# Attention with three PSUM banks for exponent products and two for score products, and later places for the turns

## The chip, the cores and the metric

One core of one Trainium2 chip runs the whole program. The metric is device time in microseconds (us), as the median of several runs. The profile is one execution, taken by the hardware profiler.

## The reference, cut to what matters

Six layers follow one another on x of shape (16, 512, 128): a LoRA mixture, causal attention, the LoRA mixture again, an expert layer, a gated linear attention, and the expert layer again. Only the causal attention is touched:

```python
qkv = einsum("bsi,oi->bso", layernorm(x), W_qkv)   # 16 sequences of 512 tokens, 16 heads of width 8
Q, K = rope(Q), rope(K)
scores = Q K^T / sqrt(8), masked to the lower triangle
x = x + (softmax(scores) V) W_o
```

## The kernel before, in words

`attention_stage` handles one sequence after the other (NB = 16), in a body of UNITS = 44 turns. Nothing is scheduled by the hardware's choice: each engine has a list written by hand, and semaphores tie the lists together.

A softmax needs the row maximum ahead of the exponent. So sequence s has its scores taken twice. In the body of sequence s - 1 the *score products* (line 839, by `score_products`) go to a PSUM bank and VectorE takes the row maxima (`row_max`, line 1043). In the body of s the *exponent products* (line 839 again, by `exponent_products`) compute the transposed scores, with the maxima carried in three further rows of the stationary operand, and ScalarE takes the exponential (line 791) into a ring of 22 slots of `probs`. Turn j of a body therefore does unit j of the exponents of s and unit j of the scores of s + 1; the two use opposite halves of the array's rows. Each gets two mask matmuls (line 848). A unit is one tile of one to four heads, 512 or 384 columns in all.

PSUM has eight banks: two for exponents (`ps_exp`, used as j % 2), three for scores (`ps_score`, j % 3), one for the weighed sums (`ps_o`), two for everything else (`ps_a`, `ps_b`). `exponent_free(j)` (line 928) makes TensorE wait until the exponential of unit j - 2 is done; `score_free(j)` (line 856) until the row maximum of unit j - 3 is done.

Other work hangs on turn numbers. E_ names are for TensorE, A_ for ScalarE, V_ for VectorE, and a step stands behind that turn's products, exponential or row maximum (lines 514 to 518). In order of a body:
- `weigh(g)` (line 942) multiplies the exponentials of group g with the values, 32 matmuls: groups 0 to 2 behind turns 14, 24 and 36, group 3 behind turn 43, at the body's end, where it waits for the last exponential.
- E_LAST_O, V_LAST_O: group 3 of the sequence before is copied by ScalarE (`end_of`, line 764, behind exponential 0), transposed (line 886) and normalised (lines 1056, 1058).
- E_MAXIMA, V_MAXIMA: the second half of this sequence's row maxima, split into bf16 parts by GpSimd (`split_maxima`, lines 710 to 716), is transposed (line 879) and copied to SBUF (line 1050), from where SyncE sends it into the operand.
- E_TOKENS, A_TOKENS, E_OUT, V_OUT: the attention's result of the sequence before is transposed (line 894; it waits for both the normalising and the copy of line 1050, since they share a bank), copied (772), projected (900) and added to x (1067).
- moments behind row maximum 1 (lines 1013 to 1018), V_NORM, E_TURN, A_TURN: layer norm of sequence s + 3, transposed (813) and copied (741).
- E_Q, V_Q, E_K, V_K, E_V, A_V: its projections (823, 824, 829) and rotations (1033 and 1035, one in each of two turns).
- GpSimd's `split` (lines 693 to 699): five operations on the rotated Q and five on the rotated K. Behind them in its list stands `split_maxima(0)` for sequence s + 1, on which TensorE's transposes at E_HALF = 29 wait (line 879), and V_HALF_READ = 31 copies the result.

SyncE's list holds, for each sequence, the maxima's second half, the writes of the split Q and K to DRAM, the maxima's first half of the next sequence, and the loads of the operands of s + 3.

Of the kernel before, what the change touches and what calls it, by code (L numbers as in the profile page):

```python
# [11 lines left out]
ACT = mybir.ActivationFunctionType  # L12
# [7 lines left out]
P = 128  # L20
NB, SEQ, D = 16, 512, 128
# [30 lines left out]
class Experts:  # L52
# [3 lines left out]
    RING = 5  # L56
# [426 lines left out]
def attention_stage(nc, m, name, w):  # L483
# [10 lines left out]
    N = SEQ  # L494
# [16 lines left out]
    WIDE = 10  # L511
    width_of = lambda w: (NT - w) * P

    E_MAXIMA, E_LAST_O, E_TOKENS, E_OUT, E_TURN, E_Q, E_K, E_V, E_HALF = 4, 3, 6, 8, 10, 12, 16, 20, 29
    A_TOKENS, A_TURN, A_V = 7, 11, 22
    V_MAXIMA, V_LAST_O, V_NORM, V_OUT, V_Q, V_K, V_HALF_READ = 5, 4, 6, 9, 13, 17, 31
    E_O, A_O, V_O = (21, 30, 41), (16, 26, 38), (23, 32, 43)
    V_W = 32
    with ExitStack() as ctx:
# [72 lines left out]
        out_psum = sem("out_psum")  # L592
        x_done = sem("x_done")

        ps_exp = [m.psum[:, 0, :], m.psum[:, 1, :]]
        ps_score = [m.psum[:, 2, :], m.psum[:, 3, :], m.psum[:, 4, :]]
        ps_o = m.psum[:, 5, :]
        is_first = lambda n: isinstance(n, int) and n == 0
        score_bank = lambda n, j: (ps_score + ps_exp)[j % 5] if is_first(n) else ps_score[j % 3]
        ps_a, ps_b = m.psum[:, 6, :], m.psum[:, 7, :]  # L600
        tiles = lambda bank: bank.rearrange("p (t c) -> p t c", c=P)
        ps_mT = m.psum[:, 6, 0:N // 2].bitcast(BF16)
# [134 lines left out]
        @block.scalar  # L737
        def _(act):
            def turn(count):
                act.wait_ge(xT_psum, count)  # L740
                act.activation(xT[:, :], ps_a, ACT.Copy).then_inc(xT_ready, 1)

            def read_v(count):
                act.wait_ge(v_psum, count)
                act.activation(v_new[:, :, :], tiles(ps_a), ACT.Copy).then_inc(v_read, 1)

            act.activation(junk[:, 2:3], m.half[:, 0:1], ACT.Exp).then_inc(exp_ready, 1)
            act.activation(junk[:, 3:4], m.half[:, 0:1], ACT.Exp).then_inc(exp_ready, 1)
            act.activation(junk[:, 1:2], m.half[:, 0:1], ACT.Exp).then_inc(o_read, 1)
            act.drain()  # L750
            def values(k):
                act.activation(v_aug[k][:, :, :, 0:DH], v_new[:, :, :].rearrange("p t (h d) -> p t h d", d=DH),
                               ACT.Copy).then_inc(v_ready, 1)

            for s in range(2):
                turn(s + 1)
                read_v(s + 1)
                act.drain()
                if s == 0:
                    act.wait_ge(stacks_set[0], 4)  # L760
                    values(0)
            act.wait_ge(stacks_set[1], 4)

            def end_of(s):

                act.wait_ge(pv_done, s * GROUPS + 2)
                act.wait_ge(oT_psum, s * 4 + 1)
                act.activation(oT[:, :], ps_o, ACT.Copy).then_inc(o_read, 1)

            def tokens_of(s):  # L770
                act.wait_ge(o_tokT_psum, s + 1)
                act.activation(o_tokT[:, :], ps_a, ACT.Copy).then_inc(o_tokT_ready, 1)

            with act.Fori(0, BODIES) as i:
                for k in range(2):
                    s = i * 2 + k

                    def read_o(g):
                        act.wait_ge(pv_done, s * GROUPS + (g + 3))
                        act.wait_ge(oT_psum, s * 4 + (g + 2))  # L780
                        act.activation(oT[:, :], ps_o, ACT.Copy).then_inc(o_read, 1)

                    for j in range(UNITS):
                        f, (kt, heads) = j // RING, FILLS[j % RING]
                        n = len(heads) * width_of(kt)
                        act.wait_ge(exp_psum, s * UNITS + (j + 1))
                        if j % RING == 0:
                            act.wait_ge(pv_done, s * GROUPS + (2 * f + 1))
                        if j % RING == WIDE:
                            act.wait_ge(pv_done, s * GROUPS + (2 * f + 2))  # L790
                        act.activation(probs[:, j % RING, 0:n], ps_exp[j % 2][:, 0:n], ACT.Exp,  # L791
                                       scale=SCALE).then_inc(exp_ready, 1)
                        if j == 0:
                            end_of(s)
                        if j == 2:
                            values(1 - k)
                        if j == A_TOKENS:
                            tokens_of(s)
                        if j == A_TURN:
                            turn(s + 3)  # L800
                        if j == A_V:
                            read_v(s + 3)
                        if j in A_O:
                            read_o(A_O.index(j))
            end_of(NB)
            tokens_of(NB)

        @block.tensor
        def _(pe):
# [23 lines left out]
            def products(out, stationary, moving, k, rows, fill, base, tile_of, spread_of):  # L833

                w, heads = fill
                n, r = width_of(w), side_of(heads[0])
                for a, hh in enumerate(heads):
                    at = (base + hh) // 2
                    last = pe.matmul(out[:, a * n:(a + 1) * n], stationary[k][r * ROWS:r * ROWS + rows, at, tile_of(w)],  # L839
                                     moving[k][r * ROWS:r * ROWS + rows, at, spread_of(w)], start=(a == 0), stop=False)  # L840
# [15 lines left out]
            def score_free(n, j):  # L856

                if not is_first(n):
                    pe.wait_ge(max_read, n * UNITS + max(j, min(j + 1, 2)))
                elif j >= 5:  # L860
                    pe.wait_ge(max_read, j - 2)
                if j % RING == 0:
                    pe.wait_ge(stack_in[j // RING], n * (16 * BLOCKS) + 16 * BLOCKS)
# [59 lines left out]
            for s in range(NB):  # L923
                k = s % 2

                def exponent_free(j):

                    pe.wait_ge(exp_ready, s * UNITS + (j + 1))
                    if j % RING == 0:
                        pe.wait_ge(m_in[j // RING], s * 32 + 32)  # L930

                def exponent_products(j):

                    products(ps_exp[j % 2], ks, qs, k, K_ALL, FILLS[j % RING], HALF * (j // RING), own_tile, later)

                def exponent_mask(j, part):

                    last = mask(ps_exp[j % 2], mask_kq, FILLS[j % RING], part, part * ROWS)
                    if part == 1:
                        last.then_inc(exp_psum, 1)  # L940

                def weigh(g):

                    f, of = g // 2, g % 2
                    pe.wait_ge(exp_ready, s * UNITS + (2 + f * RING + G_END[of]))
                    if g == 0:
                        pe.wait_ge(v_ready, s + 1)
                    pe.wait_ge(o_read, s * 4 + (g + 2))
                    for kt in range(NT):
                        n = width_of(kt)  # L950
                        fills = {h: (l, a * n) for l, (w, heads) in enumerate(FILLS) if w == kt
                                 for a, h in enumerate(heads)}
                        for hh in range(4):
                            l, at = fills[4 * of + hh]
                            last = pe.matmul(ps_o[32 * hh:32 * hh + 32, kt * P:N], v_aug[k][:, kt, 4 * g + hh, :],  # L955
                                             probs[:, l, at:at + n], start=(kt == 0),
                                             stop=(kt == NT - 1), tile_position=(0, 32 * hh))
                    last.then_inc(pv_done, 1)

                weigh_at = {f * RING + G_END[of] + 2: 2 * f + of for f in range(2) for of in range(2)}  # L960

                def turn_o(g):
                    pe.wait_ge(o_read, s * 4 + (2 + g + 1))
# [8 lines left out]
                for j in range(UNITS):  # L972
# [4 lines left out]
                    for part in range(2):  # L977
                        exponent_mask(j, part)
                        score_mask(s + 1, j, part)
                    if j in weigh_at:  # L980
                        weigh(weigh_at[j])
                    if j == E_MAXIMA:
                        turn_maxima(1, s)
                    if j == E_LAST_O:
# [15 lines left out]
                        turn_maxima(0, s + 1)  # L1000
                    if j in E_O:
                        turn_o(E_O.index(j))
                weigh(GROUPS - 1)
            pe.wait_ge(o_norm, NB * 4)
            turn_last_o(NB)
            turn_tokens(NB)
# [3 lines left out]
        def _(dve):  # L1010
# [79 lines left out]
            with dve.Fori(0, BODIES) as i:  # L1090
                for k in range(2):
                    s = i * 2 + k
                    for j in range(UNITS):
                        row_max(s + 1, j)
                        if j == 1:
                            moments((s + 2) * NT)
                        if j == V_MAXIMA:
                            read_maxima(1, s)
                        if j == V_LAST_O:
                            normalise(o_heads, channels_of(3), s * 4 + 2)  # L1100
                        if j == V_NORM:
                            normalise_x((s + 2) * NT, s + 3)
                        if j == V_OUT:
# [1203 lines left out]
```

## Time and profile before

| | |
|---|---|
| three runs | 2618.39, 2626.99, 2627.38 us |
| median | 2626.99 us |
| profiled execution, its own time | 2616.45 us |
| its span, first to last instruction | 2614.7 us |
| mean granted TensorE clock | 0.908 |
| TensorE matmul busy | 2112.2 us, 81% |
| VectorE busy | 1906.7 us, 73% |
| ScalarE busy | 1430.8 us, 55% |
| GpSimd busy | 1284.8 us, 49% |

In a row of the timeline the first number is the start in us from the span's start, the second the time from there to the end of the last instruction merged into the row, and the bracket is the engine's idle time before it with what ended it. A granted clock of 1.0 is 2.4 GHz, 0.5 is 1.2 GHz. The attention's body runs from 197.8 to about 978 us.

### The profile page before, as it was taken

To read this page: it belongs to the slowest core of one execution; us is meant where nothing else is said; L and a number is where in the kernel's file an instruction comes from. 1 tells how busy PE (TensorE), PEld (TensorE's weight loads), DVE (VectorE), ACT (ScalarE), POOL (GpSimd) and SP (SyncE) were. 2 spreads that over 40 slices of the span, in tenths; PEclk is the share of its full clock that TensorE was granted. 3 is DMA by queue.
4 is the path that set the end of the run, shared out by engine and by line. 5 is a ranking of instruction groups with operands and counts; after the bars stand their busy time and mean duration, and the time that the engine had idled before them with its cause. 6 is when DMAs were issued, how large, how long until landed. Compare 5 with 4: busy or idle time off the path is not lost. (4 is left out here: it accounts for less than half of the span.)

```text
span 2614.7 us, 50653 instructions
## 1 busy us (share of the span) xinstructions
PE 2112.2 (81%) x15620; PEld 1559.3 (60%) x15620; DVE 1906.7 (73%) x5089; ACT 1430.8 (55%) x2918; POOL 1284.8 (49%) x1209
## 2 busy tenths in 40 slices
PE   6668887887888876689979999298997899799990
PEld 5634444444444445567767887177776777678870
DVE  6676666666666666689867777288887898677775
ACT  4305555555555555577756666255453777566660
POOL 2242322322422424538874667377775388746661
PEclk8758999999999998889999999599999899999995
DMA  2021121121121124401135675110101011357657
GB/s 70 18 85 63 63 75 63 62 75 62 62 78 59 65 79 135 157 10 39 46 135 191 237 239 195 57 30 24 31 9 37 9 39 46 131 197 241 233 194 193
DMA packets 146722, 250.55 MB, mean 96 GB/s; under 512 B 20306, under 2 KB 100228, under 8 KB 136031
## 3 DMA queue, kind: packets, MB, share of 16 engines
q1 hardware_dynamic: 128350, 213.90, 24.7%
q0 software_dynamic: 18176, 34.14, 3.9%
q8 instruction: 111, 1.82, 0.3%
q14 instruction: 85, 0.69, 0.1%
HBM read 165.20 MB, written 85.63 MB: 96 GB/s over the span
## 5 line engine op out<-in xcount | busy, mean ns | idle before, releaser
L1043 DVE TENSOR_REDUCE attn_rowmax<-psum 128x1 f32<-128x512 f32 (+3 forms) x748 | 448.6, 635 | 237.7 <-PE psum L848 236.5
L791 ACT ACTIVATE attn_probs<-psum 128x512 f32<-128x512 f32 (+1 forms) x704 | 374.2, 562 | 389.0 <-PE psum L848 381.6
L839 PE MATMUL psum<-attn_qs,attn_ks 51*128 51x512 bf16 (+3 forms) x1024 | 256.1, 316 | 73.4 <-ACT attn_probs L791 68.1
L839 PE MATMUL psum<-attn_ks,attn_qs 48*128 48x512 bf16 (+3 forms) x1088 | 276.1, 324 | 7.5 <-DVE attn_rowmax L1043 5.6
L1361 POOL DMA_INDIRECT experts_answers<-ffn1a_y_rows,ffn1a_out_row x156 | 164.2, 1053 | 113.4 <-ACT ffn1a_y_rows L1431 73.5
L1361 POOL DMA_INDIRECT experts_answers<-ffn1b_y_rows,ffn1b_out_row x156 | 157.0, 1006 | 119.5 <-ACT ffn1b_y_rows L1431 81.7
L848 PE MATMUL psum<-attn_mask_qk 64*128 64x64 bf16 (+2 forms) x1496 | 195.4, 213 | 0.0
L839 PEld LDWEIGHTS psum<-attn_qs,attn_ks 51*128 51x128 bf16 x1024 | 82.5, 98 | 169.4 <-ACT attn_probs L791 101.2
L1729 DVE TENSOR_TENSOR ffn1a_hl<-ffn1a_h,ffn1a_hh 128x1024 fp32r<-128x1024 f32 x142 | 174.0, 1225 | 11.0 <-issue 0.4
L1729 DVE TENSOR_TENSOR ffn1b_hl<-ffn1b_h,ffn1b_hh 128x1024 fp32r<-128x1024 f32 x142 | 174.0, 1225 | 10.9 <-issue 0.4
L848 PE MATMUL psum<-attn_mask_kq 64*128 64x64 bf16 (+2 forms) x1408 | 181.2, 209 | 0.0
L1933 POOL TENSOR_TENSOR gla_state<-gla_state,gla_qT 128x512 f32<-128x512 f32 x128 | 160.8, 1277 | 41.5 <-DVE gla_state L2168 40.9
L1350 POOL DMA_INDIRECT experts_slots<-ffn1b_xs,ffn1b_rows x128 | 153.1, 1196 | 38.5 <-issue 38.5
L1350 POOL DMA_INDIRECT experts_slots<-ffn1a_xs,ffn1a_rows x128 | 152.1, 1188 | 38.3 <-issue 38.3
L955 PE MATMUL psum<-attn_probs,attn_v_aug 128*32 128x512 f32 (+3 forms) x2048 | 151.1, 436 | 13.4 <-ACT attn_probs L791 13.4
L848 PEld LDWEIGHTS psum<-attn_mask_qk 64*128 64x128 bf16 x1496 | 143.4, 101 | 25.2 <-issue 7.7
L2168 DVE TENSOR_TENSOR_SCAN gla_state<-psum,gla_pT 128x512 f32<-128x512 f32 x128 | 148.9, 1203 | 8.9 <-ACT gla_pT L1972 5.8
L693 POOL TENSOR_TENSOR attn_qparts<-attn_q_rot,attn_q_rot_sin 128x512 bf16<-128x512 f32 x18 | 22.8, 1269 | 264.4 <-DVE attn_q_rot_sin L1035 264.4
L848 PEld LDWEIGHTS psum<-attn_mask_kq 64*128 64x128 bf16 x1408 | 129.8, 99 | 35.5 <-issue 1.6
L2051 PEld LDWEIGHTS psum<-gla_w_orep,gla_state 128*128 128x128 f32 x1088 | 130.9, 194 | 13.4 <-issue 7.7
L2051 PE MATMUL psum<-gla_w_orep,gla_state 128*128 128x128 f32 x1088 | 134.1, 277 | 4.1 <-POOL gla_state L1933 4.1
L1727 DVE CAST ffn1b_hh<-ffn1b_h 128x1024 fp32r<-128x1024 f32 x142 | 100.3, 706 | 48.4 <-ACT ffn1b_h L1405 48.2
(424 smaller groups left out, 6292.4 us busy)
## 6 DMA issues: line engine op xcount, KB each, us to landing
ffn1a_w_ring<-experts_packed SPq DMA_DIRECT2D x39, 1026.5 KB, 5.1
ffn1b_w_ring<-experts_packed SPq DMA_DIRECT2D x39, 1026.5 KB, 5.1
attn_qs<-attn_spread SPq DMA_DIRECT2D x72, 192.0 KB
attn_ks<-attn_spread SPq DMA_DIRECT2D x72, 192.0 KB
ffn1a_x_in<-experts_slots SPq DMA_DIRECT2D x39, 264.0 KB, 4.9
ffn1b_x_in<-experts_slots SPq DMA_DIRECT2D x39, 264.0 KB
gla_answers<-experts_answers SPq DMA_DIRECT2D x32, 256.0 KB, 3.0
ffn1b_h<-experts_answers SPq DMA_DIRECT2D x16, 512.0 KB, 5.5
```

The source lines that it names most:

```text
L791: act.activation(probs[:, j % RING, 0:n], ps_exp[j % 2][:, 0:n], ACT.Exp, scale=SCALE).then_inc(exp_ready, 1)
L839: last = pe.matmul(out[:, a * n:(a + 1) * n], stationary[k][r * ROWS:r * ROWS + rows, at, tile_of(w)], moving[k][r * ROWS:r * ROWS + rows, ...
L848: return pe.matmul(tile, table[rows, part, 0:P], along(table[rows, part, P:P + ROWS], 1, len(heads)), start=False, stop=(part == 1))
L955: last = pe.matmul(ps_o[32 * hh:32 * hh + 32, kt * P:N], v_aug[k][:, kt, 4 * g + hh, :], probs[:, l, at:at + n], start=(kt == 0), stop=(kt ...
L1043: dve.tensor_reduce(rowmax[:, NT - 1 - w, h:h + len(heads)], score_bank(n, j)[:, 0:len(heads) * width_of(w)].rearrange("p (a c) -> p a c", ...
L1350: pool.indirect_dma_start(out=ex.slots[:, :], out_offset=bass.IndirectOffsetOnAxis(ap=rows[:, g, k, at:at + 1], axis=0), in_=xs[:, r % XS_ ...
L1361: pool.indirect_dma_start(out=ex.answers[:, :], out_offset=bass.IndirectOffsetOnAxis(ap=out_row[:, j % OUT_RING, t:t + 1], axis=0), in_=y_ ...
L1727: dve.tensor_copy(hh[:, u % 2, cs, :], h[:, u % 2, cs, :])
L1729: dve.tensor_tensor(hl[:, u % 2, cs, :], h[:, u % 2, cs, :], hh[:, u % 2, cs, :].bitcast(F32), ALU.subtract).then_inc(split_ready, 1)
L1933: pool.tensor_tensor(state[k][:, v, :], state[k][:, v, :], qT[k][:, :], ALU.mult).then_inc(term_ready, 1)
L2051: last = pe.matmul(ps_o[:, t, :], state[1 - k][:, v, t * P:(t + 1) * P], w_orep[:, v, :] if v < DH else w_o[:, :], start=(v == 0), stop=(v ...
L2168: dve.tensor_tensor_scan(state[k][:, v, :], bank, pT[k][:, :], 0.0, ALU.add, ALU.mult).then_inc(dv_used, 1)
```

## The change

Exponents get three PSUM banks and scores two. Turn j's exponent products now wait for the exponential of unit j - 3 and its score products for the row maximum of unit j - 2. The weighing of group 3 moves from the end of a body to behind turn 1 of the next, so `weigh` takes the sequence as an argument. `end_of` moves from behind exponential 0 to behind 2, the widening of V (`values`) from 2 to 6, and most turns' places move back by one or two. E_HALF, V_HALF_READ, the E_O, A_O and V_O places and the weighings behind 14, 24 and 36 stay.

```diff
-    E_MAXIMA, E_LAST_O, E_TOKENS, E_OUT, E_TURN, E_Q, E_K, E_V, E_HALF = 4, 3, 6, 8, 10, 12, 16, 20, 29
-    A_TOKENS, A_TURN, A_V = 7, 11, 22
-    V_MAXIMA, V_LAST_O, V_NORM, V_OUT, V_Q, V_K, V_HALF_READ = 5, 4, 6, 9, 13, 17, 31
+    E_WEIGH, E_LAST_O, E_MAXIMA, E_TOKENS, E_OUT, E_TURN, E_Q, E_K, E_V, E_HALF = 1, 5, 5, 8, 10, 11, 13, 17, 22, 29
+    A_LAST_O, A_VALUES, A_TOKENS, A_TURN, A_V = 2, 6, 9, 12, 24
+    V_LAST_O, V_MAXIMA, V_NORM, V_OUT, V_Q, V_K, V_HALF_READ = 6, 7, 8, 11, 14, 18, 31
...
-        ps_exp = [m.psum[:, 0, :], m.psum[:, 1, :]]
-        ps_score = [m.psum[:, 2, :], m.psum[:, 3, :], m.psum[:, 4, :]]
+        ps_exp = [m.psum[:, 0, :], m.psum[:, 1, :], m.psum[:, 2, :]]
+        ps_score = [m.psum[:, 3, :], m.psum[:, 4, :]]
...
-                        if j == 0:
+                        if j == A_LAST_O:
                             end_of(s)
-                        if j == 2:
+                        if j == A_VALUES:
                             values(1 - k)
...
-                    pe.wait_ge(max_read, n * UNITS + max(j, min(j + 1, 2)))
+                    pe.wait_ge(max_read, n * UNITS + (j + 1))
...
-                    pe.wait_ge(exp_ready, s * UNITS + (j + 1))
+                    pe.wait_ge(exp_ready, s * UNITS + max(j, min(j + 1, 2)))
...
-                weigh_at = {f * RING + G_END[of] + 2: 2 * f + of for f in range(2) for of in range(2)}
+                weigh_at = {f * RING + G_END[of] + 2: 2 * f + of for f in range(2) for of in range(2) if 2 * f + of < GROUPS - 1}
...
+                    if j == E_WEIGH and s > 0:
+                        weigh(s - 1, GROUPS - 1)
                     if j in weigh_at:
-                        weigh(weigh_at[j])
+                        weigh(s, weigh_at[j])
...
-                weigh(GROUPS - 1)
+            weigh(NB - 1, GROUPS - 1)
...
+                        if j == V_LAST_O:
+                            normalise(o_heads, channels_of(3), s * 4 + 2)
                         if j == V_MAXIMA:
                             read_maxima(1, s)
-                        if j == V_LAST_O:
-                            normalise(o_heads, channels_of(3), s * 4 + 2)
```

## Rows read from the trace of the kernel before

**Rows 1.** The page: busy time of each engine.

```profile
PE 2112.2 (81%) x15620; PEld 1559.3 (60%) x15620; DVE 1906.7 (73%) x5089; ACT 1430.8 (55%) x2918; POOL 1284.8 (49%) x1209
```

**Rows 2.** Stretches by sequence: us, PE, PEld, DVE, ACT, POOL busy, PEclk, DMA, GB/s.

```profile
393.93:442.07 48.14, 38.94 (x492) 21.80 (x489) 33.55 (x72) 26.46 (x52) 14.72 (x19) 0.96 0.20 68
...
637.13:686.24 49.11, 40.17 (x492) 22.57 (x489) 33.47 (x72) 26.49 (x52) 14.72 (x19) 0.93 0.20 66
...
sum 682.39, PE 555.55 PEld 311.32 DVE 469.64 ACT 370.64 POOL 205.95; mean PE 39.68 PEld 22.24 DVE 33.55 ACT 26.47 POOL 14.71
```

**Rows 3.** Waits between 250 and 960 us: total us, times, longest.

```profile
PE psum L839 <- ACT attn_probs L791: 61.5, 143, 0.5
...
PEld psum L839 <- DVE attn_rowmax L1043: 11.4, 44, 0.3
PE psum L879 <- POOL attn_mparts L716: 0.2, 1, 0.2
```

**Rows 4.** The timeline, all engines, around the end of one sequence at 393.93.

```profile
390.53 1.29 DVE L1043 TENSOR_REDUCE attn_rowmax<-psum 128x2 f32<-128x512 f32 x2 [0.47 <-PE psum L848]
...
391.63 2.36 PE L955 MATMUL psum<-attn_probs,attn_v_aug 128*32 128x512 f32 x32 [0.83 <-ACT attn_probs L791]
...
395.16 0.39 PE L839 MATMUL psum<-attn_qs,attn_ks 51*128 51x512 bf16 x1 [0.50 <-ACT attn_probs L791]
```

**Rows 5.** The timeline of that sequence: steps of the turns, and turn 13.

```profile
400.52 0.63 PE L894 MATMUL psum<-ident,attn_o_tok 128*128 128x128 f32 x4 [1.48 <-DVE attn_mT L1050]
402.54 1.73 PE L900 MATMUL psum<-attn_w_o,attn_o_tokT 128*128 128x128 f32 x8 [0.73 <-ACT attn_o_tokT L772]
405.81 0.91 PE L813 MATMUL psum<-ident,attn_xn 128*128 128x128 f32 x4
408.44 1.12 PE L823 MATMUL psum<-attn_xT,attn_w_proj 128*128 128x512 f32 x2 [0.88 <-ACT attn_xT L741]
...
410.36 0.39 PE L839 MATMUL psum<-attn_qs,attn_ks 51*128 51x512 bf16 x1
...
410.64 0.38 PE L839 MATMUL psum<-attn_ks,attn_qs 48*128 48x512 bf16 x1
...
410.84 1.08 ACT L791 ACTIVATE attn_probs<-psum 128x512 f32<-128x512 f32 x2 [1.96 <-PE psum L848]
...
410.88 0.69 DVE L1043 TENSOR_REDUCE attn_rowmax<-psum 128x1 f32<-128x512 f32 x1 [2.25 <-PE psum L848]
...
418.57 1.16 PE L829 MATMUL psum<-attn_w_v,attn_xT 128*128 128x128 f32 x8 [0.87 <-DVE attn_k_rot_sin L1035]
```

**Rows 6.** Busy time by stretches of that sequence, columns as in rows 2.

```profile
398.70:403.00 4.30, 2.09 (x27) 1.50 (x28) 4.15 (x12) 2.21 (x5) 0.00 (x0) 0.99 0.04 13
403.00:406.40 3.40, 3.40 (x30) 2.65 (x29) 1.31 (x3) 0.99 (x2) 0.00 (x0) 0.51 0.00 0
...
424.50:428.00 3.50, 2.53 (x48) 1.51 (x42) 2.66 (x5) 2.73 (x6) 2.20 (x6) 1.00 0.34 112
```

**Rows 7.** The timeline of VectorE, GpSimd and TensorE, from Q's rotation to turn 29.

```profile
412.68 0.68 DVE L1035 TENSOR_TENSOR attn_q_rot_sin<-psum,attn_sin 128x512 f32<-128x512 f32 x1
...
413.54 1.27 POOL L693 TENSOR_TENSOR attn_qparts<-attn_q_rot,attn_q_rot_sin 128x512 bf16<-128x512 f32 x1 [15.11 <-DVE attn_q_rot_sin L1035]
...
427.01 0.25 POOL L716 TENSOR_TENSOR attn_mparts<-attn_rowmax,attn_mparts 128x32 bf16<-128x32 f32 x1
...
427.41 0.38 PE L879 MATMUL psum<-attn_ident_b,attn_mparts 128*128 128x128 bf16 x4
```

**Rows 8.** Row maxima and exponentials by shape, 250 to 960 us: busy, mean ns, idle before.

```profile
L1043 DVE TENSOR_REDUCE attn_rowmax<-psum 128x1 f32<-128x512 f32 x233 | 153.7, 685 | 118.4 <-PE psum L848 118.4
...
L791 ACT ACTIVATE attn_probs<-psum 128x512 f32<-128x512 f32 x407 | 235.4, 600 | 266.6 <-PE psum L848 265.9
```

**Rows 9.** The timeline of VectorE and TensorE up to turn 36 of that sequence.

```profile
431.38 2.47 DVE L1043 TENSOR_REDUCE attn_rowmax<-psum 128x4 f32<-128x512 f32 x4
...
432.12 0.39 PE L839 MATMUL psum<-attn_ks,attn_qs 48*128 48x512 bf16 x1
```

More of the change, by code:

```diff
@@ L593, in attention_stage @@
         x_done = sem("x_done")
-        ps_exp = [m.psum[:, 0, :], m.psum[:, 1, :]]
-        ps_score = [m.psum[:, 2, :], m.psum[:, 3, :], m.psum[:, 4, :]]
+        ps_exp = [m.psum[:, 0, :], m.psum[:, 1, :], m.psum[:, 2, :]]
+        ps_score = [m.psum[:, 3, :], m.psum[:, 4, :]]
         ps_o = m.psum[:, 5, :]
         is_first = lambda n: isinstance(n, int) and n == 0
-        score_bank = lambda n, j: (ps_score + ps_exp)[j % 5] if is_first(n) else ps_score[j % 3]
+        score_bank = lambda n, j: (ps_score + ps_exp)[j % 5] if is_first(n) else ps_score[j % 2]
         ps_a, ps_b = m.psum[:, 6, :], m.psum[:, 7, :]
@@ L790, in _ @@
                             act.wait_ge(pv_done, s * GROUPS + (2 * f + 2))
-                        act.activation(probs[:, j % RING, 0:n], ps_exp[j % 2][:, 0:n], ACT.Exp,
+                        act.activation(probs[:, j % RING, 0:n], ps_exp[j % 3][:, 0:n], ACT.Exp,
                                        scale=SCALE).then_inc(exp_ready, 1)
-                        if j == 0:
+                        if j == A_LAST_O:
                             end_of(s)
-                        if j == 2:
+                        if j == A_VALUES:
                             values(1 - k)
@@ L932, in exponent_products, with weigh @@
                 def exponent_products(j):
-                    products(ps_exp[j % 2], ks, qs, k, K_ALL, FILLS[j % RING], HALF * (j // RING), own_tile, later)
+                    products(ps_exp[j % 3], ks, qs, k, K_ALL, FILLS[j % RING], HALF * (j // RING), own_tile, later)
                 def exponent_mask(j, part):
-                    last = mask(ps_exp[j % 2], mask_kq, FILLS[j % RING], part, part * ROWS)
+                    last = mask(ps_exp[j % 3], mask_kq, FILLS[j % RING], part, part * ROWS)
                     if part == 1:
                         last.then_inc(exp_psum, 1)
-                def weigh(g):
+                def weigh(s, g):
                     f, of = g // 2, g % 2
@@ L954, in weigh @@
                             l, at = fills[4 * of + hh]
-                            last = pe.matmul(ps_o[32 * hh:32 * hh + 32, kt * P:N], v_aug[k][:, kt, 4 * g + hh, :],
+                            last = pe.matmul(ps_o[32 * hh:32 * hh + 32, kt * P:N], v_aug[s % 2][:, kt, 4 * g + hh, :],
                                              probs[:, l, at:at + n], start=(kt == 0),
```

## The prediction

> **What bounds the kernel now.** I read the page first: TensorE is busy 81% of the span, but no engine is full [rows 1]. Cut by sequence, the attention's body shows why: of 48.14 us in one sequence TensorE works 38.94, VectorE 33.55 and ScalarE 26.46 [rows 2]. So the lists wait for each other, and what counts is the order. The 14 sequences from 247.45 to 929.84 us add to 682.39 us, a mean of 48.74. They come in two kinds (one row of each stands there): seven take about 48.1 at a mean granted clock of 0.96, six about 49.1 at 0.93, and one 50.6 [rows 2].
>
> The list of waits says what TensorE waits for: mostly exponentials, 61.5 us in 143 waits; its weight loads wait 11.4 us for row maxima, and the transposes of line 879 wait for GpSimd 0.2 us in all [rows 3]. Then I followed one sequence in time, the one from 393.93 to 442.07. Around its start, TensorE sits 0.83 us until the last exponential is done, weighs for 2.36 us while the two readers starve, and in turn 2 waits another 0.50 [rows 4]. Between turns 6 and 12 three waits follow: 1.48 before the token transposes, 0.73 before the output projection, 0.88 before Q's projection [rows 5]. In 398.70 to 403.00 TensorE is busy 2.09 of 4.30 us, and right behind that the granted clock falls to half (mean 0.51) for 3.40 us [rows 6]. That is the difference between the two kinds of sequence: one or two such falls.
>
> **Part by part.** I walk the new order by hand from the same point of the sequence before, with durations from these rows, and compare start times in the clock of the trace.
>
> *The last weighing.* Turn 0 now follows turn 43 at once. Its scores need row maximum 42, and turn 1's need 43. The two are the pair that starts at 390.53, with 1.29 us in all and 0.69 for one, so done at about 391.2 and 391.8 [rows 4, 8]. A wait ends 0.06 after that (432.12 behind 431.38 + 0.68 [rows 9]), and a turn of 512 columns issues in 0.28 (410.36 to 410.64 [rows 5]), so turn 1 is issued at 392.2. The weighing then waits for nothing, since turn 1 has already waited for the last exponential, and takes 2.36: turn 2 starts at 394.55 and not at 395.16 [rows 4]. Gain 0.6. Under the weighing VectorE also gets through the moments behind row maximum 1, which now stand between the row maxima of turns 1 and 2 while TensorE goes on.
>
> *Turns 2 to 8.* With three exponent banks no exponential binds here. Row maxima do: VectorE starts 0.52 after a turn of 512 columns (410.88 behind 410.36) and needs 0.69 [rows 5], plus 0.06, which makes 1.27 from turn j to turn j + 2. So turn 4 starts at 395.8 and 5 at 396.4; two sets of transposes, of about 0.4 and 0.65 [rows 5, 7], put turn 6 at 397.8, and turn 8, whose scores wait for row maximum 6, at 398.8. VectorE's list is then row maximum 6, normalise, 7, copy of the maxima, which ends at 400.06, so the token transposes start at 400.12: 0.4 before now [rows 5], and with two turns more behind them. ScalarE's copy then comes behind exponential 9 and the output projection starts at 402.36, against 402.54 [rows 5].
>
> *To turn 14.* The projection took 1.66 us because half of it ran at the low clock; the values' matmuls, of the same shape, took 1.16 at the full one [rows 5, 6]. At the full clock turn 11 would start at 403.5, its transposes end at 404.5, and the copy of xT behind exponential 12 lets Q's projection start at 406.1, where it stood at 408.44 [rows 5]. With its 1.92 us (408.44 to 410.36) turn 14 starts at 408.0 instead of 410.64 [rows 5]: a gain of 2.6. If the clock falls here as it does now, 0.5 of projection, 0.35 of turn 11, 0.25 of transposes and some mask time come back, 1.2 in all, and the gain is 1.4.
>
> *What is late next.* Q's two rotations stand behind row maxima 14 and 15 instead of 13 and 14, and the first weighing is still behind turn 14. So the second rotation now needs turn 15, which comes after the weighing. From turn 14: 0.28 + 2.36 + 0.52 to the maximum, 0.60 to its successor, 0.68 for the rotation, 4.44 in all, where now the rotation ends 413.36 - 410.64 = 2.72 after turn 14 [rows 5, 7]. GpSimd starts 0.18 later and works without a pause from 413.54 to 427.26, and line 879 follows at 427.41 [rows 7]. Turn 29 itself is as far from turn 14 as it was, and the present slack is nearly nothing: line 879 starts 0.15 after GpSimd ends and waits 0.2 us in all sequences together [rows 3, 7]. So TensorE stands about 1.6 us there. **This takes 1.7 of the 2.6 back**: line 879 starts at 426.5, against 427.41.
>
> *Two score banks.* From 431.38 four row maxima run back to back, 0.60 apart (2.47 less 0.68, by three); turn 36's scores start at 432.12, when the first of them is done [rows 9]. With two banks they need the second, 0.60 later, and the weighing of turn 36 shifts with them. In turns 37 to 42 the present limit, 0.48 + 0.60 + 0.06 = 1.14 for two turns of 512 by the exponential, gives way to 1.27 by the row maximum [rows 5, 8], but the third exponent bank lets turns 41 and 42 go sooner: nothing. Loss 0.6 to 0.7.
>
> The bounds of this trade: if every wait for an exponential went, 61.5 us of 14.7 sequences, the kernel would gain 15 x 4.2 = 63 us [rows 3]; if every turn outside the long steps, some 20, paid 0.13 per two, it would lose 15 x 1.3 = 20. I take the walk, which lies near the second end, because VectorE needs 0.685 for what ScalarE does in 0.600 [rows 8], and is late in the same turns.
>
> *At nothing.* K's rotations and V move by one or two turns with the same distances; the wait of 0.87 for K's rotation [rows 5] moves from the values to the transposes of turn 21. SyncE issues the same transfers in the same order: the two sends of the maxima's second half go out at about 400, as now, and are needed at turn 22, 17 us later; the six writes of Q and K and the loads behind them follow GpSimd, so come up to 1 us sooner, and serve the next sequence. `end_of` and the widening of V run while ScalarE waits.
>
> *The clock.* Today 424.50 to 428.00, with 2.53 of 3.50 us busy, has the full clock [rows 6]. The new wait falls into just that stretch, behind turns that already wait for row maxima, and makes it look like 398.70 to 403.00, which the fall follows. So I expect a fall in turns 30 to 36 of most sequences. A further fall costs 49.11 - 48.14 = 0.97 [rows 2]; I count 0.6, since row maxima bind part of those turns anyway. In the early place the walk has TensorE busy about 2.05 of the 3.95 us from 398.4 to 402.36 (turn 8 with 0.5, the token transposes with 0.63, turns 9 and 10 with 0.9), hardly denser than the 2.09 of 4.30 of now; I count the fall, 1.2, in every second sequence.
>
> **The sum for a sequence**: -2.6 + 1.7 + 0.6 = -0.3 against 48.14 at the full clock throughout; against the mean of 48.74 that is -0.9. With 0.6 and 0.6 for the clock, +0.3. Fifteen sequences have the new border: +4.5 us on the profiled execution's 2616.45, or 2621. That execution is 10.5 below the median of the three runs, 2626.99, and near the fastest, 2618.39; the spread of 9 us is about what 0.5% means, and 0.5% is what a measurement of this kernel can tell from no change. **2621**, no change; its own range 2610 to 2632.
>
> **Rivals.**
> - *Faster, the clock stays up.* If the denser early stretch keeps the full clock and the wait at turn 29 does not lower it, 15 x -0.9 = -13.5: 2603. For it: the waits that stand ahead of the early fall now are spread over more turns. Against: the wait on GpSimd is new. Chance 0.28.
> - *Slower, GpSimd's chain is not paid for.* Its place is line 879 at turn 29, its price what GpSimd ends after that turn's masks, and it decides from about 0.1 us of lateness. If the early clock falls in every sequence as now, the border's gain is 1.4, the chain takes 1.7, VectorE 0.6 and the late fall 0.6 to 1.0: +1.5 to +1.9 on 48.14, so +0.9 to +1.3 on the mean: 2630 to 2636. For it: there is no slack today. Chance 0.20.
> - *Slower, no trade at all.* The third exponent bank does nothing, as the row maximum binds at the same turns, and every pair of free turns pays 0.13: 0.6 more per sequence on the forecast, 2630 to 2640. Against: the waits for exponentials are five times those for row maxima [rows 3]. Chance 0.10. In 424.50 to 428.00 TensorE cycles through its banks with waits of some 0.5 us each, and the granted clock stays at 1.00 [rows 6]. The Trainium skill (TensorE: Matmul & The Clock Gate, section A second HAM failure mode: psum-queue depth-cycling) says that a TensorE that idles briefly and often between groups while it cycles PSUM banks goes back and forth between its two clock levels. By that rule a shorter score ring would bring falls in further stretches, 0.97 each, and a time near 2636; these rows do not bear it out for the short waits.
>
> **How the numbers follow.** Forecast 0.42, the others 0.28, 0.20 and 0.10. Faster by over 0.5%: 0.28; within: 0.42; slower: 0.30. The range goes from a little under the fast case, 2598, to 2645, over the slow ones and up to their times from the median rather than from the profiled execution. The 63 us end is left out for the reason above.
>
> **What would show it.** Right: the weighing in the middle of turns 1 and 2 with no wait before it; turn 14 earlier by 1.4 to 2.6 within a sequence; line 879 waiting on L716 by 1 to 2 us in each sequence; more waits of line 839 on row maxima than on exponentials; a clock of half behind turn 29. Wrong: no wait on GpSimd at turn 29, or a body whose clock stays at 1.0, or waits on row maxima that stay at some 0.3 us.

## The result, and the profile after

The changed kernel takes 2648.03 us (median of 4, 2643.68 to 2662.57), against 2624.2 us for the kernel before in the same comparison: a ratio of 1.0106, interval 1.0069 to 1.0143. (This and the ratios below are estimated from all runs of a comparison; they are not quotients of the two medians.) The profiled execution of it has a span of 2641.9 us, against 2614.7. A profile shows one execution only: of its kernel's runs it is the longest for the banks alone, the weighing alone and the last kernel below, and the shortest for the changed kernel and the fp32 fill. The difference lies in the attention's body: its 16 sequences run from 195.07 to 1000.52 us, 805 us long, where before they ran from 197.83 to 975.62, 778 us.

Stretches by sequence of the changed kernel (us, busy of TensorE, weight loads, VectorE, ScalarE and GpSimd, granted clock, DMA): two of 14, and their sum.

```profile
398.05:449.06 51.01, 42.70 (x489) 22.70 (x489) 33.85 (x74) 26.57 (x53) 14.72 (x19) 0.93 0.19 64
449.06:497.61 48.55, 40.73 (x488) 22.54 (x489) 33.73 (x74) 26.35 (x53) 14.70 (x19) 0.96 0.20 67
...
sum 703.19, PE 590.19 PEld 316.06 DVE 473.46 ACT 370.02 POOL 205.83; mean PE 42.16 PEld 22.58 DVE 33.82 ACT 26.43 POOL 14.70
```

The mean is 50.23 us, against 48.74 [rows 2]. No engine other than TensorE has more to do: VectorE 33.82 against 33.55, ScalarE and GpSimd as before. TensorE has the same instructions and is busy 42.16 us instead of 39.68, so its instructions themselves have become slower. The waits between 250 and 960 us, total, times and longest:

```profile
PEld psum L839 <- DVE attn_rowmax L1045: 105.7, 219, 1.2
PE psum L839 <- DVE attn_rowmax L1045: 42.5, 114, 0.8
...
PE psum L879 <- POOL attn_mparts L716: 18.6, 12, 1.7
PEld psum L839 <- ACT attn_probs L791: 17.8, 67, 0.5
...
PE psum L839 <- DMA attn_ks<-attn_spread: 5.2, 8, 0.9
```

The waits for exponentials have become waits for row maxima (11.4 before in the weight loads [rows 3]), line 879 now waits for GpSimd in 12 of 14 sequences, and there is a new kind: turn 0's score products wait for the DMA of K's operand. The steps of the sequence from 449.06, on TensorE's timeline:

```profile
450.16 2.36 PE L955 MATMUL psum<-attn_probs,attn_v_aug 128*32 128x512 f32 x32
...
457.90 0.63 PE L894 MATMUL psum<-ident,attn_o_tok 128*128 128x128 f32 x4 [0.90 <-DVE attn_mT L1052]
460.14 1.16 PE L900 MATMUL psum<-attn_w_o,attn_o_tokT 128*128 128x128 f32 x8 [0.71 <-ACT attn_o_tokT L772]
461.79 0.66 PE L813 MATMUL psum<-ident,attn_xn 128*128 128x128 f32 x4
464.00 1.12 PE L823 MATMUL psum<-attn_xT,attn_w_proj 128*128 128x512 f32 x2 [0.89 <-ACT attn_xT L741]
466.29 2.36 PE L955 MATMUL psum<-attn_probs,attn_v_aug 128*32 128x512 f32 x32
```

Here is what the walk promised: the last weighing starts with no wait, the output projection takes 1.16 us and not 1.73 [rows 5], because the clock does not fall there any more. Then the second half, TensorE and GpSimd:

```profile
470.57 1.26 POOL L693 TENSOR_TENSOR attn_qparts<-attn_q_rot,attn_q_rot_sin 128x512 bf16<-128x512 f32 x1 [16.48 <-DVE attn_q_rot_sin L1037]
...
484.02 0.25 POOL L716 TENSOR_TENSOR attn_mparts<-attn_rowmax,attn_mparts 128x32 bf16<-128x32 f32 x1
...
484.42 0.38 PE L879 MATMUL psum<-attn_ident_b,attn_mparts 128*128 128x128 bf16 x4 [1.54 <-POOL attn_mparts L716]
```

GpSimd ends its chain at 484.27 and line 879 follows, after a wait of 1.54 that was nothing before [rows 7]. The stretches around it:

```profile
481.60:485.00 3.40, 1.83 (x27) 1.06 (x25) 1.82 (x4) 1.78 (x5) 2.11 (x6) 1.00 0.34 115
485.00:488.50 3.50, 3.50 (x44) 2.76 (x39) 2.07 (x4) 1.65 (x3) 0.00 (x0) 0.53 0.36 118
```

And from TensorE's timeline the weighing behind turn 36 in the sequence before this one:

```profile
440.64 4.06 PE L955 MATMUL psum<-attn_probs,attn_v_aug 128*32 128x512 f32 x32
```

Behind the wait the granted clock falls to half; 11 of the 14 sequences have such a fall. In the sequence of 48.55 us it is the only one, and the weighing of turn 36 takes its 2.36. In the one of 51.01 a second fall meets the weighing, which takes 4.06. Seven of the 14 sequences have a fall at that weighing: four of them behind one at turn 29, two behind one at turn 21 or 22, one behind an early one at turn 9.

### The profile page after: what moved, and what is told of

Same layout as the page of the kernel before. It is cut to its first block and busy times, and to the rows that moved or that the text cites. A ratio compares the mean times of both kernels' runs of the same rounds, so it can differ in the third digit from the quotient of the medians.

```text
span 2641.9 us, 50653 instructions
## 1 busy us (share of the span) xinstructions
PE 2152.4 (81%) x15620; PEld 1562.2 (59%) x15620; DVE 1910.3 (72%) x5089; ACT 1429.5 (54%) x2918; POOL 1282.8 (49%) x1209
## 5 line engine op out<-in xcount | busy, mean ns | idle before, releaser
L839 PE MATMUL psum<-attn_qs,attn_ks 51*128 51x512 bf16 (+3 forms) x1024 | 246.0, 316 | 9.9 <-ACT attn_probs L791 4.9
L955 PE MATMUL psum<-attn_probs,attn_v_aug 128*32 128x512 f32 (+3 forms) x2048 | 167.1, 470 | 0.8 <-ACT attn_probs L791 0.8
L839 PEld LDWEIGHTS psum<-attn_ks,attn_qs 48*128 48x128 bf16 x1088 | 85.1, 98 | 131.5 <-DVE attn_rowmax L1045 126.1
L1729 DVE CAST ffn1a_hh<-ffn1a_h 128x1024 fp32r<-128x1024 f32 x142 | 100.2, 705 | 50.2 <-ACT ffn1a_h L1407 50.1
```

Of the source, the lines that this page charges most:

```text
L1729: dve.tensor_copy(hh[:, u % 2, cs, :], h[:, u % 2, cs, :])
```

## The experiments

Each run stands beside runs of the kernel before on its own chip, so ratios are compared, not times.

**GpSimd's maxima first.** In the changed kernel the split of the maxima goes ahead of K's five operations.

```diff
-                    split(i * 2 + (k + 3), i * 2 + (k + 2))
+                    split(i * 2 + (k + 3), i * 2 + (k + 2), (0,))
                     split_maxima(0, i * 2 + (k + 1))
+                    split(i * 2 + (k + 3), i * 2 + (k + 2), (1,))
```

> The changed kernel, but GpSimd splits the first half of the next sequence's row maxima between its five operations on Q and its five on K, not behind both. Theory 1 (GpSimd's chain: TensorE stands at turn 29, its clock falls behind that, and the operand loads behind it come late): the wait of line 879 falls below 0.3 us a sequence, no fall of the clock at turns 29 to 36, a sequence takes 47.9 to 48.5 us instead of about 50, and the time is 2605 to 2622. Theory 2 (two score banks: TensorE now waits for row maxima in most free turns): the wait at turn 29 goes, but the time stays at 2638 to 2650.

2621.98 us, ratio 1.0035 (1.0006 to 1.0064), where the change has 1.0106. The wait of line 879 is gone, and most of the loss with it. But what the expectation said of turn 36 did not hold. Three of its sequences:

```profile
438.95:496.29 57.34, 50.13 (x488) 25.12 (x489) 33.88 (x74) 26.47 (x53) 14.70 (x19) 0.79 0.17 57
...
544.42:592.20 47.78, 41.27 (x489) 21.72 (x489) 33.85 (x74) 26.43 (x53) 14.74 (x19) 0.96 0.20 68
...
786.67:833.23 46.56, 39.67 (x488) 21.42 (x489) 33.85 (x74) 26.63 (x53) 14.73 (x19) 1.00 0.20 67
```

With the clock up throughout, the new order takes 46.56 us. With one fall, at turn 36, it takes 47.78; and the sequence of 57.34, which starts with a wait for the DMA at turn 0, runs at a mean clock of 0.79. In 11 of its 14 sequences a fall meets the weighing of turn 36 (seven before). So the GpSimd chain is one cause, not the only one.

**A filled wait.** Ten useless bf16 matmuls in the wait at turn 29 of the changed kernel, and then, in another run, two fp32 ones.

```diff
                         pe.wait_ge(v_read, s + 3)
+                        for _ in range(10):
+                            pe.matmul(ps_a, ks[k][0:K_QK, 4, 0:P], qs[k][0:K_QK, 4, :], start=True, stop=True)
                         turn_maxima(0, s + 1)
...
+                        for _ in range(2):
+                            pe.matmul(ps_a, w_proj[:, 0, :], xT[:, :], start=True, stop=True)
```

> The changed kernel with ten more matmuls of 128x512 bf16 in each sequence, behind turn 29, ahead of the transposes that wait for GpSimd; they write to a bank that the transposes overwrite and compute nothing that is used. Theory 1 in its clock part: these 2.1 us of added work fit into the wait of 1.6 to 2.6 us and keep the clock at 1.0 up to turn 43; the weighing of turn 36 takes 2.4 us in every sequence instead of 3 to 4.5 in half of them, and with more work the time falls to 2618 to 2632. If the wait alone cost the time and not the clock behind it: 2645 to 2660.

> The changed kernel with two fp32 matmuls of 128x128 by 128x512 (Q's projection once more, into a bank that is overwritten) in the wait at turn 29, in place of ten bf16 ones on 48 rows, with which the clock fell all the same. If the fall behind turn 29 comes from the wait of TensorE: the clock stays at 1.0 up to turn 36 in most sequences and the time is 2618 to 2638 with 1.9 us of work more in each. If the fall does not come from the wait: 2650 to 2670.

The first takes 2661.19, ratio 1.018 (1.015 to 1.0209); the second 2651.53, 1.0147 (1.0107 to 1.0186). Both expectations of a gain missed. In the first the clock fell behind turn 29 in nine of the 14 sequences, although TensorE was busy all through the wait; the stretches of one of them, at turn 29 and behind it:

```profile
540.50:543.00 2.50, 2.46 (x15) 1.02 (x15) 1.00 (x2) 0.92 (x3) 1.38 (x5) 0.95 0.46 154
543.00:546.00 3.00, 3.00 (x23) 1.80 (x24) 0.69 (x1) 0.60 (x1) 0.00 (x0) 0.50 0.41 140
```

The same stretches of the run with the fp32 fill:

```profile
481.00:485.00 4.00, 3.96 (x33) 2.14 (x33) 1.93 (x4) 1.81 (x4) 1.73 (x5) 1.00 0.57 193
485.00:489.00 4.00, 3.33 (x48) 1.82 (x45) 3.59 (x9) 2.70 (x5) 0.00 (x0) 1.00 0.05 14
```

With fp32 work the clock stays at 1.00 behind turn 29, and the weighing of turn 36 takes 2.36 us, in all 14 sequences. So it is what TensorE does there that sets the clock behind it. The median did not fall; the ratio is 1.0147 where the changed kernel has 1.0106, and the two intervals overlap. Two things take up what the clock gives back there: the fill, 27.8 us of work where the wait had been 18.6, and new falls around turn 0, where the last weighing takes 3.4 to 4.1 us in five of the 14. In the two profiled executions the 14 sequences take 694.3 us with the fill (250.61 to 944.90) and 703.2 without, so there the clock gives back a little more than that. That the falls behind turn 29 make the loss of the whole run is therefore not shown by this experiment.

**The banks alone**, on the kernel before: the bank lines of the diff and the two waits, nothing else.

> The kernel before with the banks alone (three for exponents, two for scores); every place and the last weighing as before. Theory 1: 2618 to 2638, as the waits move from exponentials to row maxima at little cost. Theory 2: 2640 or more, with weight loads of line 839 waiting over 80 us for row maxima.

2643.74, ratio 1.0101 (1.0074 to 1.0128): theory 2 was right here. One of its sequences, and the sum of the 14:

```profile
760.31:811.51 51.20, 43.99 (x493) 23.77 (x490) 33.87 (x72) 26.51 (x52) 14.72 (x19) 0.90 0.19 64
...
sum 716.76, PE 615.90 PEld 332.22 DVE 474.69 ACT 371.11 POOL 205.84; mean PE 43.99 PEld 23.73 DVE 33.91 ACT 26.51 POOL 14.70
```

Its waits between about 250 and 960 us:

```profile
PEld psum L839 <- DVE attn_rowmax L1043: 112.9, 223, 1.1
PE psum L839 <- DVE attn_rowmax L1043: 53.0, 112, 0.8
...
PEld psum L839 <- ACT attn_probs L791: 2.2, 13, 0.2
```

Row maxima hold TensorE back instead of exponentials, and the clock has a fall at turn 36 in every sequence, where the kernel before has none, beside the early one, which lasts 6.8 us in each (766.58 to 773.40 in the row above): 0.90 throughout. The Trainium skill (TensorE: Matmul & The Clock Gate, section A second HAM failure mode: psum-queue depth-cycling) says that short idling between groups, while TensorE cycles its PSUM banks, brings its clock down and up again. The trace agrees here, with 0.90 against 0.96 and 0.93 before [rows 2].

**The places alone**: the changed kernel with two exponent and three score banks.

> The changed kernel with the banks of before (two for exponents, three for scores); the later places and the last weighing behind turn 1 stay. Theory 1: line 879 still waits over 1 us a sequence, the clock falls there, and the time is 2635 to 2655. Theory 2: 2600 to 2620, faster than before.

2652.27, ratio 1.0132 (1.0087 to 1.0176): as theory 1 had it, the places and the moved weighing lose by themselves. The waits of this run:

```profile
PE psum L879 <- POOL attn_mparts L716: 19.3, 13, 1.6
...
PE psum L839 <- DMA attn_ks<-attn_spread: 15.8, 12, 2.3
```

The wait for the DMA, 5.2 us in the changed kernel, is 15.8 here. That was in neither theory.

**The first weighing behind turn 15**, with three and two banks and then with two and three.

```diff
-                weigh_at = {f * RING + G_END[of] + 2: 2 * f + of ...
+                weigh_at = {f * RING + G_END[of] + 2 + (f == 0 and of == 0): 2 * f + of ...
```

> The changed kernel with one place moved: the first weighing stands behind turn 15, not 14, so that both rotations of Q come before it or under it, as in the kernel before. Theory 1 (GpSimd's chain and what follows it): GpSimd starts 2.4 us sooner in each sequence, line 879 does not wait, the loads behind it are in time for turn 0, no fall of the clock at turns 29 and 0; time 2600 to 2620. A fall at turn 36 may stay, as the row maxima still hold turns 31 to 36 back. If the places of the rotations were not the cause: 2640 or more.

> The same place moved, and the banks of before (two for exponents, three for scores). If two score banks lower the clock at turn 36 by holding turns 31 to 36 back, the weighing there now takes 2.4 us in nearly every sequence, a sequence takes 46.5 to 47.5 us, and the time is 2590 to 2605, below the run with three and two. If the third exponent bank is of use once the places are right: no better than that run, 2605 to 2625.

2633.67, ratio 1.0068 (1.0048 to 1.0088), and 2629.12, 1.0045 (1.0022 to 1.0068). Each gains on its counterpart, but less than expected, and line 879 waits on: 15.7 us in 14 sequences of the first. GpSimd does start sooner, 2.70 us behind the start of exponential 14 and not 4.18, and it never waits for K's rotation. But TensorE comes to turn 29 sooner as well: exponential 29 starts 15.5 us behind exponential 14, where it had been 16.5. So of the wait of 1.54 us 1.1 is left. In the second the wait for the DMA is 21.4 us.

**The last weighing alone**, on the kernel before.

```diff
+                    if j == 1 and s > 0:
+                        weigh(s - 1, GROUPS - 1)
...
-                weigh(GROUPS - 1)
+            weigh(NB - 1, GROUPS - 1)
...
-                        if j == 0:
+                        if j == 1:
                             end_of(s)
```

> The kernel before with the last weighing alone moved: behind turn 1 of the next body, with the copy of its result behind exponential 1; banks and all other places as before. By the walk of the prediction the border gains 0.6 us in 15 sequences, and the moments go under the weighing: 2600 to 2612, if no fall of the clock is moved onto a long step. If the last weighing has to do with the loss: 2622 or more.

2634.44, ratio 1.0043 (1.0004 to 1.0082). This is the run that told most. TensorE's timeline at the start of a sequence, turn 0 and the weighing:

```profile
394.48 0.37 PE L839 MATMUL psum<-attn_ks,attn_qs 48*128 48x512 bf16 x1 [1.27 <-DMA attn_ks<-attn_spread]
...
395.12 4.03 PE L955 MATMUL psum<-attn_probs,attn_v_aug 128*32 128x512 f32 x32
```

The score products of turn 0 wait 1.27 us for K's operand, 20.0 us in 14 sequences, and the weighing behind them takes 4.03 and not 2.36, at the low clock. SyncE issues that load last of this half (both halves of the tile's rows, 1.45 us):

```profile
387.41 1.45 SPq L636 DMA_DIRECT2D attn_ks<-attn_spread  x2
```

The issue ends at 388.86, 5.6 us ahead of turn 0. In the kernel before it went out from 433.88 to 435.33, 6.7 us ahead of turn 0 at 442.07: the wait and the weighing at a body's end had covered it, with a little over a microsecond more.

**The loads sooner.** SyncE sends the loads of the first half of Q's operand ahead of the maxima, K's behind them. Four kernels: with the last weighing alone moved, on the changed kernel with maxima first, on that one with the old banks, and on the kernel before.

```diff
                     write(1, k, s + 3)
+                    sp.wait_ge(exp_psum, s * UNITS + UNITS // 2)
+                    stack(0, k, s + 3, (0,))
                     maxima(0, 1 - k, s + 1)
+                    stack(0, k, s + 3, (1,))
```

> The kernel before with the last weighing moved as in the run of the weighing alone, and SyncE's list changed: the loads of the first half of Q's operand go out ahead of the sends of the row maxima, those of K behind them. Theory 3 (the weighing at a body's end covered the last 3 us of the operand loads; without it turn 0 waits for them, and the clock falls right before the weighing): the loads of K are issued 1.6 us sooner behind fewer bytes, the wait of line 839 for the DMA goes from 20 us to below 5, and the time is 2598 to 2616. If the loads are not the cause: 2625 or more, as with the weighing alone.

> The changed kernel with GpSimd's split of the maxima ahead of K's five operations, and the loads of Q's operand ahead of the sends of the maxima. Theory 3: the remaining waits for the DMA at turn 0 (4.2 us in four sequences, with the clock falling behind two of them) go; what is left is the fall at turn 36, as the row maxima hold turns 31 to 36 back; 2605 to 2618. If the loads are not at issue: 2618 to 2630.

> The same with the banks of before (two for exponents, three for scores): later places, last weighing behind turn 1, maxima first, loads of Q early. Two score banks as a cause of their own: the fall at turn 36 is gone, a sequence takes 46.3 to 47.5 us, 2580 to 2602, clearly below the run with three and two. If the third exponent bank is of use: no faster than that run.

> The kernel before with SyncE's list changed alone: the loads of Q's operand ahead of the sends of the maxima. There turn 0 does not wait for the loads, so all theories expect no change: 2608 to 2628, within 0.5% of before.

The first takes 2567.04, ratio **0.9826** (0.9802 to 0.9851): the fastest of all, by more than expected. The second takes 2618.01, 1.0012 (0.9995 to 1.003); the third 2609.7, 0.999 (0.9978 to 1.0003); the last 2614.69, 1.0004 (0.9995 to 1.0014), no change, as expected. The third missed its 2580 to 2602: its wait for the DMA is still 14.1 us; with the maxima first K's parts stand later in GpSimd's list, but that this is the cause was not tried. One part of its expectation held: no fall meets the weighing of turn 36 in any of its 14 sequences, where the second, with three and two banks, has nine. Sequences of the first:

```profile
377.68:422.40 44.72, 37.29 (x488) 20.83 (x488) 33.46 (x74) 26.36 (x53) 14.70 (x19) 1.00 0.22 73
...
466.98:514.20 47.22, 40.10 (x488) 22.78 (x488) 33.74 (x74) 26.41 (x53) 14.70 (x19) 0.93 0.21 69
...
sum 635.43, PE 533.55 PEld 299.30 DVE 469.58 ACT 369.31 POOL 205.84; mean PE 38.11 PEld 21.38 DVE 33.54 ACT 26.38 POOL 14.70
```

45.39 us a sequence against 48.74, ten of 14 at a clock of 1.00, with the old places, the old banks and no wait for the DMA.

**The rest of the split.** The changed kernel with the loads sooner and nothing else; and the fastest kernel with three and two banks.

> The changed kernel with SyncE's order alone changed: the loads of the first half of Q's operand ahead of the sends of the maxima. If the loads make the loss: the waits of line 839 for the DMA (5.2 us) go, as do the falls of the clock at turn 0, and the time is 2612 to 2630. If GpSimd's chain at turn 29 and two score banks make it: 2635 to 2650, with falls at turns 29 to 36 as in the changed kernel.

> The kernel with the old places, the last weighing moved and the loads of Q early, which took 2567 us, with three exponent banks and two score banks in place of two and three. If two score banks are a cause of their own: 2585 to 2615, 1% and more above that kernel, with the waits of line 839 on row maxima up from 4.4 us to over 80. If the banks cost only together with late loads or late GpSimd: within 0.5% of 2567.

2647.11, ratio 1.0116 (1.0084 to 1.0149): in the changed kernel the loads alone are not the loss. And 2589.68, ratio 0.9887 (0.9864 to 0.9909), against 0.9826: two score banks cost 0.6% where nothing else is late, a little less than the 1% I had put. Two sequences of it:

```profile
668.22:713.50 45.28, 39.68 (x489) 21.52 (x489) 33.71 (x74) 26.48 (x53) 14.73 (x19) 1.00 0.22 72
713.50:760.32 46.82, 41.21 (x488) 21.91 (x489) 33.68 (x74) 26.37 (x53) 14.74 (x19) 0.96 0.21 70
```

At the full clock 45.28 against 44.72 and 44.58: 0.6 us by the banks. Five of the 14 are like the first row; the other nine have one fall or more, and the smallest of them takes 1.5 us more (46.8). In five of the nine the fall meets the weighing of turn 36; none does in the fastest kernel.

The two kernels of this heading, at 1.0116 and 0.9887, differ in the places alone, so the later places cost 2.3%, the largest part of all. GpSimd's chain is about 1.0 of it, since maxima first brings 1.0116 to 1.0012. The rest, 1.2, is there with no wait for GpSimd and only 0.7 us of waits for the DMA.

## Why the prediction was wrong

It forecast no change, 2621, with 2598 to 2645; the change is slower by 1.06%, at 2648.03. In the profiled executions a sequence grew by 1.49 us (48.74 to 50.23), where the sum had +0.3.

- **Up to turn 14: right.** The walk had 2.6 us of gain at the full clock; turn 14 starts 16.86 us after turn 0 (449.06 to 465.92), where the walk has 16.74. But the later places have no part in that gain: from the last weighing to that of turn 14 it is 16.13 us here (450.16 to 466.29), and 15.36 with the old places in the last kernel above (669.33 to 684.69). The early fall of the clock went in all 14 sequences but one. The forecast had charged 0.6 for it in the mean: mis-sized, in the other direction.
- **GpSimd's chain: right.** The walk had 1.6 us of wait at line 879; 1.54 was measured, 18.6 us in 12 waits (the two sequences without one had a fall of the clock at turn 21 or 22, ahead of it). Taking the chain away brings the ratio from 1.0106 to 1.0035.
- **Two score banks: right in the price at the full clock, 0.6 to 0.7,** and only there. The same 0.6 stands between 45.28 and 44.6. But they also bring the fall at turn 36, which the sum did not charge to them: a fall lengthens the weighing there in 5 to 14 of the 14 sequences of every profiled kernel with two score banks except the one with the fp32 fill (none), and in none of those with three except the places alone (one). In the profile of the banks alone they cost 2.46 us a sequence (51.20 against 48.74).
- **The clock: the step that failed.** The fall behind turn 29 was forecast and is there. Its price was set at 0.6, since row maxima bind part of those turns anyway. The five sequences with that fall alone take 48.47 to 49.19 us, where the walk has 47.8 (48.14 less 0.3) at the full clock: 0.6 to 1.4 more, so 0.6 was the low end. But in seven a fall comes behind turns 31 to 36, where TensorE waits for row maxima, and meets the weighing of turn 36, which then takes 3.78 to 4.06 and not 2.36; these sequences take 50.11 to 53.75 us. An estimate for the mean: 46.56 (the sequence at the full clock with the maxima first) and the wait of 1.54 make 48.1, so the clock costs 2.1 of the 50.23, where the sum had 1.2 for it, 0.6 of that for the late falls. The early fall of the kernel before had met short steps [rows 6]; the walk moved falls without asking what would run in them.
- **"At nothing": also wrong, though little of this time hangs on it.** The loads were said to serve the next sequence with time to spare. They are needed at its turn 0, and the moved weighing takes their cover. In the changed kernel this makes 5.2 us of waits, and in two of the 14 sequences (50.39 and 50.61 us) a fall at the last weighing, which takes 3.62 there; sending them early gains nothing by itself (1.0116). With the old places it is the whole loss of the moved weighing: 1.0043 with late loads, 0.9826 with early ones.
- The rival that came nearest was the slow one on GpSimd's chain: its place and its condition held, and its 2630 to 2636 stands on the profiled execution's 2616.45, for which 2643.68 was measured; it was too low by the same price of the clock. The third rival, at 0.10, named what the second lacks, a loss by the two score banks; at the full clock it is the 0.6 that the sum had, and what comes on top are the falls at turn 36.

Not settled: how the loss divides between the later places and K's late operand once the old banks are back (0.999 with maxima first and early loads against 0.9826 with the old places). With three and two banks the later places cost 1.2% with hardly a wait for the DMA, so most of these 1.6% are likely theirs; the waits for the DMA of 14.1 us are part of it, and a run with the old banks, the new places and no such wait was not made. Which of the later places costs what was not tried either. Nor is it shown by what two score banks lower the clock; that the waits for row maxima do it is argued from where the falls lie.

## What to carry to other kernels

A step that waits at a body's end also covers what has not landed yet: ahead of moving it, look up for every transfer and every helper engine by which turn it is needed and by how little it makes it today. Moved with the loads of Q sent ahead of the maxima and with nothing else, the last weighing made the kernel 1.7% faster; within the whole change the kernel came out 1.1% slower, as the later places and the banks lose more than it wins. And a wait costs more than its length when TensorE's clock falls behind it: price the fall by the longest step that can lie in it.

## What the runs showed of the hardware

- The clock fell in nine of 14 sequences behind a wait filled with ten bf16 matmuls of 48 rows, during which TensorE was busy 2.46 of 2.50 us in the stretch shown, and in none of 14 behind one filled with two fp32 matmuls on 128 rows, with 3.96 of 4.00. I had expected the first to keep the clock up as well.
- In its profile, the kernel with the banks alone settled to sequences of 51.19 to 51.20 us, ten of them in a row, each with its falls at the same turns and a mean clock of 0.90, while the kernel before varied between 48.1 and 50.6. Why it locks was not tried.
- Of the four loads of a half of Q's and K's operands, issued one behind the other, K's two were waited for until 5.6 us after their issue had ended (388.86 to 394.48), in the run with the weighing alone.
